# SiLU as one ScalarE function in two feed-forwards and a convolution module

### Which function is being tuned?

```python
def _swish(x):
    return x * jax.nn.sigmoid(x)

def _ffn(x, ng, nb, w1, b1, w2, b2):
    h = _ln(x, ng, nb)
    h = _swish(h @ w1.T + b1)          # 64 -> 256
    return h @ w2.T + b2               # 256 -> 64

def _conv(x, c_ng, c_nb, pw1_w, pw1_b, dw_w, dw_b, bn_g, bn_b, pw2_w, pw2_b):
    h = _ln(x, c_ng, c_nb)
    h = h @ pw1_w.T + pw1_b
    a, g = jnp.split(h, 2, axis=-1)
    h = a * jax.nn.sigmoid(g)
    h = h.transpose(0, 2, 1)
    h = jax.lax.conv_general_dilated(h, dw_w[:, None, :], ...) + dw_b[:, None]   # 31 taps
    h = h * (BN_SCALE * bn_g)[:, None] + bn_b[:, None]
    h = _swish(h)
    return h.transpose(0, 2, 1) @ pw2_w.T + pw2_b

def _forward(x, ...):
    x = x + 0.5 * _ffn(_ln(x, g_ffn1, b_ffn1), ...)
    x = x + _mhsa(_ln(x, g_mhsa, b_mhsa), ...)
    x = x + _conv(_ln(x, g_conv, b_conv), ...)
    x = _ln(x + 0.5 * _ffn(_ln(x, g_ffn2, b_ffn2), ...), g_out, b_out)
    return x
```

### Which lines change?

Both feed-forwards and the convolution module call the function Silu of ScalarE, which writes the hidden tile itself. The Identity, the tanh of u/2 and VectorE's product go, and in the convolution VectorE's scaled half too. The bias is used unhalved, the scale of the batch norm as well, and one small GpSimd product of the preparation goes. The table set that is loaded ahead is `silu_and_others` in place of `exp_and_others`. The tanh of the gate in the convolution module stays.

```diff
             then(pool.tensor_scalar(c_bias[:], cst("c_bias"), 0.5, None, ALU.mult))
-            then(pool.tensor_scalar(c_scale[:, 0:1], cst("c_bn_g"), 0.5 / math.sqrt(1 + EPS), None, ALU.mult))
+            then(pool.tensor_scalar(c_scale[:, 0:1], cst("c_bn_g"), 1.0 / math.sqrt(1 + EPS), None, ALU.mult))
             then(pool.tensor_scalar(c_scale[:, 1:2], cst("c_dw_b"), c_scale[:, 0:1], None, ALU.mult))
-            then(pool.tensor_scalar(c_row[:, 0], cst("c_bn_b"), 0.5, None, ALU.mult))
-            then(pool.tensor_tensor(c_scale[:, 1:2], c_scale[:, 1:2], c_row[:, 0, 0:1], ALU.add))
+            then(pool.tensor_tensor(c_scale[:, 1:2], c_scale[:, 1:2], cst("c_bn_b")[:, 0:1], ALU.add))
...
-                act.preload_act_table_set("exp_and_others")
+                act.preload_act_table_set("silu_and_others")
                 turned(1, ACT.Identity, c_in, P, cst(f"c_{name}_ng"), cst(f"c_{name}_nb"))
                 for h in range(2):
                     for f in range(2):
                         i = 2 * h + f
-                        bias = c_bias[:, 2 * n + f:2 * n + f + 1]
+                        bias = cst("c_bias")[:, 2 * n + f:2 * n + f + 1]
                         act.wait_ge(sem("c_hid_psum"), 4 * n + i + 1)
-                        act.activation(c_half[:, i], (PB, PC)[f][:, columns(h)], ACT.Identity, scale=0.5, bias=bias)
-                        act.activation(c_tanh[:, i], (PB, PC)[f][:, columns(h)], ACT.Tanh, scale=0.5, bias=bias)\
-                           .then_inc(sem("c_tanh"), 1)
+                        act.activation(c_hid[:, f, columns(h)], (PB, PC)[f][:, columns(h)], ACT.Silu, bias=bias)\
+                           .then_inc(sem("c_hid"), 1)
...
             rstd(1, 1)
-            act.preload_act_table_set("exp_and_others")
+            act.preload_act_table_set("silu_and_others")
             turned(1, ACT.Identity, c_in, P, cst("c_c_ng"), cst("c_c_nb"))
...
             for h in range(2):
                 act.wait_ge(sem("c_conv"), h + 1)
-                act.activation(c_ctanh[:, h], c_conv[:, h], ACT.Tanh, scale=c_scale[:, 0:1], bias=c_scale[:, 1:2])\
-                   .then_inc(sem("c_ctanh"), 1)
+                act.activation(c_silu[:, h], c_conv[:, h], ACT.Silu, scale=c_scale[:, 0:1], bias=c_scale[:, 1:2])\
+                   .then_inc(sem("c_silu"), 1)
...
-            def hidden(n):
-                for i in range(4):
-                    dve.wait_ge(sem("c_tanh"), 4 * n + i + 1)
-                    dve.scalar_tensor_tensor(c_hid[:, i % 2, columns(i // 2)], c_tanh[:, i], 1.0, c_half[:, i],
-                                             ALU.add, ALU.mult).then_inc(sem("c_hid"), 1)
-
...
-            hidden(0)
             feed_forward_sum(0, c_x[:, 0], 0)
...
                 dve.tensor_tensor(c_conv[:, h], c_acc[:, h, 0], PC[:, h * 512:h * 512 + HW], ALU.add).then_inc(sem("c_conv"), 1)
-                dve.wait_ge(sem("c_conv"), h + 1)
-                step(dve.tensor_scalar(c_chalf[:, h], c_conv[:, h], c_scale[:, 0:1], c_scale[:, 1:2], ALU.mult, ALU.add))
-
-            def silu(h):
-                settle()
-                dve.wait_ge(sem("c_ctanh"), h + 1)
-                dve.scalar_tensor_tensor(c_silu[:, h], c_ctanh[:, h], 1.0, c_chalf[:, h], ALU.add, ALU.mult).then_inc(sem("c_silu"), 1)
...
             for h in range(2):
                 convolved(h)
-                silu(h)
             convolution_sum(0)
...
-            hidden(1)
```

### Where does the old version spend its time?

How to read it: one execution, slowest core, us unless ns; L and a number is a source line. 1 busy time by engine, 2 the same in 40 slices (tenths; PEclk the granted TensorE clock), 3 DMA queues, 4 the chain that set the end, 5 groups by cost and what they waited for, 6 DMA issues and landing times.

```text
span 463.0 us, 5139 instructions
## 1 busy us (share of the span) xinstructions
PE 353.9 (76%) x1696; PEld 196.5 (42%) x1696; DVE 324.0 (70%) x695; ACT 189.9 (41%) x314; POOL 184.9 (40%) x131
## 2 busy tenths in 40 slices
PE   2889985894988868877868995466986784847994
PEld 1478873541332223333454441253653472634441
DVE  3574523569989989899864289666667798575275
ACT  3556434378575556766420101722561303720101
POOL 4565951006899997888770000401641000100000
PEclk9979995697699999999976997557698595556998
DMA  8600000000000000000000000000000000000001
GB/s 338 283 1 1 2 2 1 0 0 1 1 0 0 0 0 0 0 1 0 1 0 0 0 1 1 0 0 0 2 1 0 1 0 1 0 1 1 0 0 23
DMA packets 1462, 7.73 MB, mean 17 GB/s; under 512 B 288, under 2 KB 672, under 8 KB 928
## 3 DMA queue, kind: packets, MB, share of 16 engines
q1 hardware_dynamic: 1440, 7.45, 4.1%
HBM read 7.19 MB, written 0.26 MB: 16 GB/s over the span
## 4 chain that ended last, share of the span: by engine, by line
PE 27%; DVE 23%; ACT 5%; issue 3%; POOL 3%; DVEq 0%; POOLq 0%
PE psum_b L1532 4%; PE psum_a L1663 3%; PE psum_b L1663 3%; DVE ln_stats L875 3%; DVE room L1233 3%; PE psum_d L1695 2%; POOL room L342 2%; DVE ln_aff L1107 2%; PE psum_a L1609 2%; DVE ln_out L895 2%; DVE ln_mv L878 2%; ACT room L691 2%; DVE room L1082 1%; PE psum_d L1679 1%; PE psum_c L1679 1%
## 5 line engine op out<-in xcount | busy, mean ns | idle before, releaser
L342 POOL TENSOR_TENSOR room<-room 128x1024 f32<-128x1024 f32 x31 | 72.9, 2357 | 12.0 <-PE psum_b L1532 8.5
L1532 PE MATMUL psum_b<-room,pack_g 128*128 128x512 f32 x120 | 57.6, 603 | 8.3 <-POOL room L342 8.3
L1609 PE MATMUL psum_a<-pack_g,ln_out 128*128 128x128 f32 x48 | 14.1, 443 | 31.3 <-DVE ln_out L895 31.3
L1532 PEld LDWEIGHTS psum_b<-room,pack_g 128*128 128x128 f32 x120 | 21.6, 189 | 32.6 <-issue 18.4
L571 ACT ACTIVATE room<-room,m_a 128x1020 f32<-128x1020 f32 x28 | 31.9, 1139 | 6.5 <-DVE room L984 4.4
L272 POOL TENSOR_TENSOR room<-room 128x768 f32<-128x768 f32 x8 | 21.5, 2712 | 15.1 <-PE psum_b L1339 6.3
L790 DVE TENSOR_TENSOR room<-room 128x1536 f32<-128x1536 f32 x8 | 22.4, 2852 | 4.7 <-PE psum_b L1339 4.7
L1609 PEld LDWEIGHTS psum_a<-pack_g,ln_out 128*128 128x128 f32 x48 | 8.4, 178 | 39.7 <-DVE ln_out L895 26.2
L427 ACT ACTIVATE ln_ve<-ln_mv,pack_gx 128x4 f32<-128x4 f32 x20 | 5.9, 297 | 45.3 <-DVE ln_mv L878 45.3
L585 ACT ACTIVATE room<-psum_c 128x1024 f32<-128x1024 f32 x18 | 18.4, 1023 | 12.1 <-PE psum_c L1511 10.9
L579 ACT ACTIVATE room<-psum_c 128x1024 f32<-128x1024 f32 x14 | 14.3, 1024 | 20.6 <-PE psum_c L1505 20.6
(11 more groups left out here) (373 smaller groups left out, 884.9 us busy)
## 6 DMA issues: line engine op xcount, KB each, us to landing
pack_gc<-in_gc SPq DMA_DIRECT2D x1, 1593.0 KB, 13.7
pack_gm<-in_gm SPq DMA_DIRECT2D x1, 1196.0 KB, 10.3
pack_gm<-in_gm SPq DMA_DIRECT2D x1, 1192.0 KB, 16.1
pack_g<-in_g SPq DMA_DIRECT2D x1, 1151.5 KB, 6.4
pack_g<-in_g SPq DMA_DIRECT2D x1, 1012.0 KB, 8.0
pack_gx<-in_gx SPq DMA_DIRECT2D x1, 640.5 KB, 3.6
out<-room SPq DMA_DIRECT2D x2, 128.0 KB, 2.4
pack_low<-in_low SPq DMA_DIRECT2D x1, 224.0 KB, 8.0
```

The source lines that it names most:

```text
L342: pool.tensor_tensor(m_hc[:, k % 2], m_h[:, k % 2], m_cs[k], ALU.mult).then_inc(sem("m_hc"), 1)
L1532: last = pe.matmul(PB[:, h * 512:(h + 1) * 512], ident, m_hc[:, slot, h * 512:(h + 1) * 512], start=first, stop=last_one, skip_group_check ...
L1609: last = pe.transpose(PA[0:cols, t * P:(t + 1) * P], src(t), ident)
```

### How long did it take before?

| | before |
|---|---|
| median of 3 runs | 463.8 us (460.64 to 464.71) |
| profiled execution | 464.89 us, span 463.0 us |
| mean granted TensorE clock | 0.833 |
| busy TensorE / VectorE / ScalarE / GpSimd | 353.9 / 324.0 / 189.9 / 184.9 us |
| shares of the chain that ended last | TensorE 27%, VectorE 23%, ScalarE 5%, GpSimd 3%, issue 3% |

### Faster or slower?

Faster: a run takes 1.1% less time than it did.

| | before | after |
|---|---|---|
| first timing, median of 5 and 5 runs | 463.52 us (460.62 to 464.71) | 457.95 us (455.73 to 462.67) |
| second timing, median of 23 and 12 runs | 462.21 us (460.08 to 465.34) | 459.32 us (457.60 to 463.33) |
| span of the profiled executions | 463.0 us | 460.8 us and 461.4 us |
| busy TensorE / VectorE / ScalarE / GpSimd | 353.9 / 324.0 / 189.9 / 184.9 us | 354.7 / 315.6 / 185.4 / 184.0 us |

The ratio of the first timing is 0.9894, 95% interval [0.9847, 0.9941]; that of the second 0.9951 [0.9911, 0.9991]. Both ratios say faster, by 1.1% (4.9 us) and by 0.5% (2.3 us). The profiled execution of the first timing, at 462.67 us its slowest, counts as slow and is left out of that ratio, though not of the median; the second profile is of a fast one, and shows the same. Executions of one and the same kernel differ by 5 to 8 us.

The account below looks back on a forecast made before the run. The prediction took a serial chain of VectorE, ScalarE and TensorE hand-overs as the bound: 2.0 + 0.95 + 1.6 = 4.5 us less, 463.8 to 459.3 us, 8 in 10 between 456.0 and 462.5.

Parts of the forecast that it names:

- The three releases: Second product in first feed-forward 2.0 us sooner, in second 0.95 us; convolution's residual sum 1.6 us sooner.
- new limit: Both feed-forwards: TensorE's first product of the second half bounds the second product's start, near 297.3 and 398.3 us.
- the end of the 32 matmuls: First feed-forward: the second product's matmuls run 7.09 us without a gap, and their end releases the next step.
- The rival by which a SiLU takes four times a tanh: SiLU blocks: several passes, four times tanh's cost, two more table loads, 469 us; chance of a slower kernel 0.04.
- The table loads: Whole kernel: their number stays if the gate's tanh is in the SiLU set; a reload would take back about 1.3 us.
- so the gain is kept: First feed-forward: the 2.0 us gained at the second product passes on to the next step in full.
- a tail that is one chain to the end: After the convolution's residual sum: one serial chain to the kernel's end, after that sum's 1.6 us gain.
- the clock is low in the feed-forwards whichever way: Both feed-forwards: the clock stays low with or without the change; no size was given.

### Why was the prediction right in its sum of releases, and where it was wrong?

**The main cause of the measured gain.** Three hand-overs come sooner, by 4.8 us together: the hidden tile reaches TensorE without Identity and VectorE's product in both feed-forwards, and the convolution's SiLU in one step. Two later stretches without a changed instruction, each with a rise of TensorE's granted clock in it, return 2.8 us (1.65 and 1.15) in both profiled executions of the changed kernel, whose spans are 460.8 and 461.4 us against 463.0 us.

**The three releases, forecast as 2.0, 0.95 and 1.6 us.** They measured 2.14, 1.04 and 1.63 us, and again 2.14, 1.04 and 1.63 in a second profile. The forecast said that the second product of a feed-forward would have TensorE's own first product of the other half as its new limit. That is shown: with every SiLU of the feed-forwards evaluated twice, the second products started only 0.30 us later, and with VectorE's hop put back in the second feed-forward not at all. With the hop put back in the first feed-forward its second product started 0.79 us later. In the old kernel Identity, tanh and the hop stood in series and reached 2.14 and 1.04 us past that limit, far more than either part alone. One detail was wrong and cost nothing: it is not the end of the 32 matmuls that releases the next step, but the end of the first half's, since the first residual sum starts 3.71 us behind their start, in both kernels.

**SiLU costs what tanh costs.** The rival by which a SiLU takes four times a tanh fell: a 128x512 block from PSUM took 0.68 to 0.69 us with Silu and 0.69 to 0.74 us with tanh, and where eight of them stood in a row both went from 0.68 to 0.74 us: Identity and tanh in turn in the old kernel, SiLU alone with every block evaluated twice. The Trainium skill says in "ScalarE activation tables: per-element evaluation and per-set limits", section "What a function is on this engine", that with the same operands the instruction costs the same whichever table is read; the trace agrees by those numbers.

**The table loads, forecast as unchanged.** So it was: from the first feed-forward on there are six loads of 1.28 us before and after, none is added ahead of the gate's tanh, and that tanh takes 0.47 us in both. In the changed kernel it is evaluated behind the load of the SiLU set.

**The step that failed: "so the gain is kept", and a tail that is one chain to the end.** The chain is there, but its pieces have no fixed length. The prediction noted that the clock is low in the feed-forwards whichever way, which held, and did not ask when it rises afterwards: it put at nothing a term of 2.8 us. In the old kernel the granted clock rose from 0.5 to 1.0 (from 1.2 to 2.4 GHz) about 8.6 us after the last residual sum of the first feed-forward (315.1 against 306.45), in time for the input products of the attention's second half. In the changed kernel it rose 14.2 us after it (318.3 against 304.10): counted from the table load in the first feed-forward, the sum stands 2.15 us sooner and the rise 3.4 us later. The same instructions up to the first row maximum took 15.14 us in place of 13.94. At the second mixture of experts the rise stood still, 131.7 us behind that load in both kernels, and the work came 3.15 us sooner: the first four 512-column products took 3.42 us in place of 1.85 us and the products as a whole 16.95 us in place of 15.38.

**That the loss belongs to the shorter feed-forward and not to chance.** With the feed-forwards changed alone, the stretch from the second product of the first feed-forward to the end of the convolution's taps took 82.28 us, with the whole change 82.14 and 82.14 us, with the convolution changed alone 80.51, before 80.49. The two kernels with the long stretch reached the first feed-forward at 289.8 us and at 292.4 and 293.1 us, the two with the short one at 289.8 and 292.6 us, so the length does not go by how the front ran. With the whole change and a delay of 0.79 us put into the first feed-forward by VectorE's hop it took 81.10 and 81.17 us: the delay was returned in full, and the clock rose 10.0 us after the last residual sum and not 14.2. With a delay of 0.30 us, from evaluating every SiLU twice, the rise stood where it does without one, and the stretch took 81.90 us. So somewhere between 0.30 and 0.79 us of delay the rise comes 3.4 us sooner; what decides it is not shown. Each of these kernels was profiled once, the changed one twice. The kernel with the 0.79 us of delay measured 459.31 us, the changed kernel without it 459.32 us, side by side, ratios to the old kernel 0.992 and 0.995. Of the 2.14 us that the first feed-forward gains, 0.5 us arrive at the taps.

The Trainium skill says in "TensorE: Matmul & The Clock Gate", section "Part 1: The HAM clock gate (the "warmup" mystery)", that the gate's timing is "free-running — it doesn't reset when your kernel starts". By it, a shift of the work against the gate could gain or lose. No run here shows whether the gate starts anew with a kernel. The traces agree that its changes do not follow the work: behind the table load in the first feed-forward, seven of eight changes of the granted clock stand at the same distance from it in both kernels to 0.01 us, with the work up to 3.2 us sooner, and the eighth came 3.4 us later while the work came 2.15 us sooner.

**The size.** Forecast 459.3 us, 4.5 us less. Measured 457.95 us in the first timing (ratio 0.9894) and 459.32 us in the second (0.9951). That the second median is the forecast to 0.02 us is luck: the forecast set out from 463.8 us, and that timing has the old kernel at 462.21 us; and three releases sized within 0.14 us each stand beside a return of 2.8 us that was not forecast at all. The second agrees with the profiles, where 4.8 less 2.8 leaves 2.0 us, or 0.996. The first, 1.1% or 4.9 us, was better by 2.9 us than these profiles explain; its interval [0.985, 0.994] and that of the second [0.991, 0.999] overlap. I hold other draws of the clock in the unchanged front for the likely cause, since a stretch at low clock from about 25 to 31 us, present in most profiles, is absent in the one whose front is 4 us shorter. It fits that two of the first timing's five executions of the changed kernel, 455.73 and 455.98 us, ran at a mean clock of 0.848, above all twelve of the second timing (0.831 to 0.844); what they did in their fronts was not profiled, so this is argued and not shown.

### What carries over to other kernels?

Price a shortened hand-over by the release that takes its place, here the consumer's own earlier work, and not by the busy time that goes: 8.4 us less of VectorE and 4.5 us less of ScalarE were worth 4.8 us of chain. Then look past the changed stretch for the next rise of TensorE's granted clock; work that moves ahead of it runs at half rate, and a gain of a few microseconds can be returned there by half or more, as 2.8 of 4.8 us were here. A change of one to three microseconds is better judged by stretches between two named instructions than by the time of the whole kernel, which here differed by 5 to 8 us between executions of the same kernel.

### What did the runs show of the hardware that I had not expected?

A delay can cost nothing at all: 0.79 us of waiting put into the first feed-forward was followed by 1.04 us less up to the last tap, and by 1.2 us less in the tail, as each time the clock rose 3.4 us sooner than without it. At the tail the work itself stood only 0.24 us sooner, counted from the table load.

A VectorE instruction with two SBUF inputs of 128x512 took 0.69 us when GpSimd rested and up to 1.75 us beside a GpSimd product of the same size; that, and not the arithmetic, made the first feed-forward's two products end later, and the gain there 1.1 us larger than in the second. The two slow ones and the GpSimd products beside them, in the old kernel:

```profile
296.31 1.28 DVE L1144 SCALAR_TENSOR_TENSOR room<-room 128x512 f32<-128x512 f32 x1 [2.54 <-ACT room L661]
297.52 1.75 DVE L1144 SCALAR_TENSOR_TENSOR room<-room 128x512 f32<-128x512 f32 x1
...
296.00 1.04 POOL L255 TENSOR_TENSOR room<-room,ln_r 128x512 f32<-128x512 f32 x1
297.12 1.60 POOL L401 TENSOR_TENSOR room<-room,c_row 128x512 f32<-128x512 f32 x1
```

Each VectorE instruction ends about 0.55 us behind the end of the GpSimd product that started ahead of it (297.59 against 297.04, 299.27 against 298.72), as if it had waited for it. The Trainium skill lists in "GPSIMD Engine Reference", section "1. Specifications", contention with VectorE instructions that have two SBUF inputs; the trace agrees: with VectorE's hop put back into the changed kernel, the first two passes took 2.20 us together in the first feed-forward, and 1.29 us in the second, where GpSimd was idle.
